# The loops of projection, finish and filter, written out with constants in place of loop registers

### What is the reference?

```python
# third block: a linear layer trained while it runs, over 12544 tokens of 256 channels, 8 heads of 32
xn = _ln(xf, ln_w, ln_b, EPS_OUT)                       # tokens, layer norm
XQ = _rope(heads(xn @ q_w.T), L)                        # projection
XK = _rope(heads(xn @ k_w.T), L)
XV = heads(xn @ v_w.T)
ttt_lr = jax.nn.sigmoid(jnp.einsum('bnkc,hdc->bhnkd', Xc, lr_w) + lr_b.reshape(1, NH, 1, 1, 1))
_, out = jax.lax.scan(step, (W1_0, b1_0), (chunk(XQ), chunk(XK), chunk(XV), eta.transpose(2, 0, 1, 3, 4)))
return _ln(out, post_w, post_b, EPS_IN) @ o_w.T         # finish
...
# fourth block: a 4 x 4 filter on each channel
out = jax.lax.conv_general_dilated(xr, w, window_strides=(1, 1), padding=((PAD0, PAD1), (PAD0, PAD1)), ...)
...
x = x + _L2_conv_ref(_gn(x), ...)
x = x + _L3_conv_ref(_gn(x), L3_conv_kernel)
```

### Which lines change?

`skewed` becomes a plain loop of the program that builds the kernel: all turns are written out, and the tile's number is a constant in every wait and address. The helpers lose their branch for register values, and `wait_apart`, which in the loop set a wait apart from the computing of its count, becomes a plain wait. The order of the stages in a turn and all operations stay as they are.

```diff
-def skewed(eng, stages, n, tail=0):
-    most = max(lag for lag, _ in stages)
-
-    def turn(i, m, odd):
+def skewed(stages, n):
+
+    for i in range(n + max(lag for lag, _ in stages)):
         for lag, stage in stages:
-            back = odd - lag
-            if not isinstance(i, int) or 0 <= i - lag < n:
-                stage(i - lag, back % 2, m + back // 2)
-
-    lead = (most + 3) // 2 * 2
-    for i in range(lead):
-        turn(i, i // 2, i % 2)
-    with eng.Fori(lead // 2, (n - tail) // 2) as m:
-        turn(2 * m, m, 0)
-        turn(2 * m + 1, m, 1)
-    for i in range(n - tail, n + most):
-        turn(i, i // 2, i % 2)
+            if 0 <= i - lag < n:
+                stage(i - lag, (i - lag) % 2, (i - lag) // 2)
 
 def reused(eng, sem, s):
-    if not isinstance(s, int) or s >= 2:
+    if s >= 2:
         eng.wait_ge(sem, s - 1)
 
 def stored(eng, sems, p, h, each=16):
-    if not isinstance(h, int) or h >= 1:
+    if h >= 1:
         eng.wait_ge(sems[p], h * each)
 
-def wait_apart(eng, done, sem, value):
-    if not isinstance(value, int):
-        eng.compute_val(value)
-        eng.wait_ge(done, 1)
-    eng.wait_ge(sem, value)
...
-                skewed(pool, [(5, target), (2, deviation), (3, rotate)], TILES)
+                skewed([(5, target), (2, deviation), (3, rotate)], TILES)
...
-                    wait_apart(dve, b_read, stat_done, s + 1)
+                    dve.wait_ge(stat_done, s + 1)
...
-                    wait_apart(dve, b_read, y_read, (s + 1) * 4)
+                    dve.wait_ge(y_read, (s + 1) * 4)
```

More of the change, by code:

```diff
@@ L675, in store_scan @@
                                  row[:, p, :, :].rearrange("p h r -> p (h r)")).then_inc(row_stored[p], 16)
-                skewed(sp, [(4, store_q), (5, store_scan)], TILES)
+                skewed([(4, store_q), (5, store_scan)], TILES)
                 for p in range(2):
@@ L752, in features @@
                     nc.scalar.copy(kqT[:, p, :], pt[p][:]).then_inc(kqT_ready, 1)
-                skewed(act, [(4, rate), (0, normalise), (4, features)], TILES)
+                skewed([(4, rate), (0, normalise), (4, features)], TILES)
             @block.tensor
@@ L803, in turn_over @@
                     last.then_inc(t_done, 1)
-                skewed(pe, [(4, turn_over), (1, project)], TILES)
+                skewed([(4, turn_over), (1, project)], TILES)
             @block.vector
@@ L894, in second_halves @@
                     rotated(s, p, HD // 2).then_inc(tB_ready, 1)
-                skewed(dve, [(2, mean), (2, minus_variance), (2, variance), (4, scaled_keys), (2, keys_queries), (4, less_values),
+                skewed([(2, mean), (2, minus_variance), (2, variance), (4, scaled_keys), (2, keys_queries), (4, less_values),
                              (2, first_halves), (4, target_sums), (2, values_rates), (4, centre), (2, second_halves)], TILES)
@@ L1390, in later @@
         def later(s, n=1):
-            return not isinstance(s, int) or s >= n
+            return s >= n
         with nc.Block() as block:
@@ L1407, in load @@
                     sp.dma_start(q[:, p], k.q_dram[bass.ds(s * GT, GT)].rearrange("t p c -> p t c")).then_inc(q_loaded[p], 16)
-                skewed(sp, [(0, load)], STEPS)
+                skewed([(0, load)], STEPS)
             @block.gpsimd
@@ L1422, in heads @@
                                             ALU.mult).then_inc(zw_ready, 1)
-                skewed(pool, [(1, heads)], STEPS)
+                skewed([(1, heads)], STEPS)
             @block.scalar
@@ L1459, in norm @@
                                        t_ps[b][:].rearrange("p (a t) -> p a t", a=CT)[:, :, 0:n]).then_inc(t_read, 1)
-                skewed(act, [(2, deviation), (1, head_deviation), (2, norm), (0, squares)], STEPS)
+                skewed([(2, deviation), (1, head_deviation), (2, norm), (0, squares)], STEPS)
             @block.tensor
@@ L1498, in project @@
                             last.then_inc(y_done, 1)
-                skewed(pe, [(2, project)], STEPS)
+                skewed([(2, project)], STEPS)
             @block.vector
@@ L1562, in add @@
                                                            op0=ALU.add, op1=ALU.add).then_inc(y_read, 1)
-                skewed(dve, [(2, stats), (1, sums), (2, shifts), (1, heads), (4, block_stats), (3, add)], STEPS)
+                skewed([(2, stats), (1, sums), (2, shifts), (1, heads), (4, block_stats), (3, add)], STEPS)
 TAPS = 4
@@ L1614, in later @@
         def later(u, n):
-            return not isinstance(u, int) or u >= n
+            return u >= n
         with nc.Block() as block:
@@ L1626, in store @@
                     sp.dma_start(rows[t][:, bass.ds(s * STRIP, STRIP)], out[:, t, :]).then_inc(stored_x[t], 16)
-                skewed(sp, [(0, store)], CT * BLOCKS)
+                skewed([(0, store)], CT * BLOCKS)
                 for t in range(CT):
@@ L1646, in gather @@
                 def gather(u, t, s):
-                    last_strip = isinstance(s, int) and s == BLOCKS - 1
-                    lo = PAD0 if isinstance(s, int) and s == 0 else 0
+                    last_strip = s == BLOCKS - 1
+                    lo = PAD0 if s == 0 else 0
                     hi = SRC - 1 if last_strip else SRC
@@ L1668, in gather @@
                     move(BLOCKS - 1, 1, 0, SRC - 1).then_inc(src_ready, 1)
-                skewed(act, [(0, gather)], CT * BLOCKS, tail=2)
+                skewed([(0, gather)], CT * BLOCKS)
             @block.tensor
@@ L1697, in multiply @@
                             last.then_inc(o_done, 1)
-                skewed(pe, [(0, turn_over), (1, multiply)], CT * BLOCKS)
+                skewed([(0, turn_over), (1, multiply)], CT * BLOCKS)
             @block.vector
@@ L1732, in add @@
                         nc.vector.tensor_tensor(dst[:, :, b, :], img[:, :, b, :], filtered, ALU.add).then_inc(o_read, 1)
-                skewed(dve, [(0, pixels), (1, add)], CT * BLOCKS)
+                skewed([(0, pixels), (1, add)], CT * BLOCKS)
 INPUTS = {
```

### Where does the old version spend its time?

How to read it: one execution, slowest core, us unless ns; L and a number is a source line. 1 busy time by engine, 2 the same in 40 slices (tenths; PEclk the granted TensorE clock), 3 DMA queues, 4 the chain that set the end, 5 groups by cost and what they waited for, 6 DMA issues and landing times. The chain is left out here.

```text
span 3187.4 us, 127292 instructions
## 1 busy us (share of the span) xinstructions
PE 2188.0 (69%) x49112; PEld 1615.4 (51%) x49112; DVE 2727.1 (86%) x10562; ACT 1358.3 (43%) x4849; POOL 1101.6 (35%) x1329
## 2 busy tenths in 40 slices
PE   1000000477777679999999999999999999556689
PEld 0000000344444457776667776677676777423379
DVE  6999999799999868888888888888888888699966
ACT  5101100255555445555555555555555555344455
POOL 0000000178888733333333333333333333234300
PEclk8555555799999955555555555555555555576789
DMA  4000000133333322222222222222222222232212
GB/s 167 0 0 0 0 0 0 70 129 135 135 135 135 142 45 46 46 46 45 47 44 46 46 46 46 44 46 46 45 46 46 44 46 45 71 115 92 69 65 104
DMA packets 379976, 197.15 MB, mean 62 GB/s; under 512 B 260016, under 2 KB 349368, under 8 KB 378296
## 3 DMA queue, kind: packets, MB, share of 16 engines
q1 hardware_dynamic: 378216, 189.41, 21.3%
q10 hardware_dynamic: 1232, 0.39, 0.1%
HBM read 98.14 MB, written 91.52 MB: 60 GB/s over the span
## 5 line engine op out<-in xcount | busy, mean ns | idle before, releaser
L1045 POOL TENSOR_TENSOR scan_lhs<-scan_raw_sb,scan_pair_mask 128x128 f32<-128x128 f32 x392 | 170.4, 456 | 1006.9 <-ACT scan_raw_sb L1084 1006.9
L1107 ACT ACTIVATE scan_sc_root<-scan_st 128x1 f32<-128x1 f32 x784 | 159.0, 203 | 615.1 <-DVE scan_st L1311 610.8
L1185 PE MATMUL scan_z_ps<-scan_grad,scan_lhs_scaled 32*32 32x32 f32 x6264 | 301.8, 246 | 115.9 <-DVE scan_grad L1328 92.9
L1037 POOL TENSOR_SCALAR scan_kq_blocks<-scan_kq_compact,constants 128x256 f32<-128x256 f32 x392 | 359.4, 932 | 9.2 <-DMA scan_kq_compact<-dram_kq_features 9.2
L764 PE MATMUL ps_qk<-constants,proj_w_nat 128*128 128x128 f32 x8 | 2.2, 434 | 499.8 <-DMA proj_b_row<-in_ttt_b_dram 499.8
L1191 PE MATMUL scan_w_ps<-scan_grad,scan_lhs_scaled 32*64 32x32 f32 x6264 | 341.8, 300 | 0.0
L1117 ACT ACTIVATE scan_lhs_scaled<-scan_lhs,scan_sc_rq 128x128 f32<-128x128 f32 x784 | 315.1, 402 | 23.8 <-DVE scan_sc_rq L1316 14.2
L460 DVE SCALAR_TENSOR_TENSOR pool<-pool,limits 128x12768 f32<-128x12768 f32 (+2 forms) x24 | 322.1, 13422 | 2.4 <-POOL pool L398 1.6
L1185 PEld LDWEIGHTS scan_z_ps<-scan_grad,scan_lhs_scaled 32*32 32x32 f32 x6264 | 190.9, 140 | 248.9 <-DVE scan_grad L1328 237.5
L1309 DVE CUSTOM_DVE_ANT_0 scan_sc_y<-scan_z_ps,scan_g_lr 128x32 f32<-128x32 f32 x784 | 150.3, 192 | 169.5 <-PE scan_z_ps L1185 149.6
L1191 PEld LDWEIGHTS scan_w_ps<-scan_grad,scan_lhs_scaled 32*64 32x64 f32 x6264 | 237.2, 199 | 50.1
(11 more groups left out here) (294 smaller groups left out, 5707.7 us busy)
## 6 DMA issues: line engine op xcount, KB each, us to landing
dram_scan_rows<-proj_row SPq DMA_DIRECT2D x98, 272.0 KB, 2.1
scan_rows<-dram_scan_rows SPq DMA_DIRECT2D x784, 34.0 KB, 2.1
dram_kq_features<-proj_kqT SPq DMA_DIRECT2D x98, 256.0 KB, 2.1
scan_kq_compact<-dram_kq_features SPq DMA_DIRECT2D x196, 128.0 KB, 2.4
image<-in_x_dram SPq DMA_DIRECT2D x8, 1568.0 KB, 19.9
dram_q_tokens<-proj_qk_rotated SPq DMA_DIRECT2D x98, 128.0 KB, 1.7
dram_scan_outputs<-scan_zbar SPq DMA_DIRECT2D x784, 16.0 KB, 1.6
fin_z<-dram_scan_outputs SPq DMA_DIRECT2D x14, 896.0 KB, 5.1
```

Of the source, the lines that this page charges most:

```text
L1037: nc.gpsimd.tensor_scalar(kqE[:, p, :, :, j // 2, j % 2, :], kqc[:, j // 2, :, p * CH:(p + 1) * CH, :], k.chan_head[:, j % 2:j % 2 + 1], N ...
L1185: last = nc.tensor.matmul(out[rows_of(r)], pairs[rows_of(r)], grads[rows_of(r)], start=False, stop=True)
```

### What were the times without the change?

| what | before |
|---|---|
| median of 3 runs | 3191.93 us (3188.84 to 3193.99) |
| profiled execution, own time | 3189.16 us |
| its span | 3187.4 us |
| busy over the span | TensorE 69%, VectorE 86%, ScalarE 43%, GpSimd 35% |

### Faster or slower?

New time over old: 1.0209, so slower.

The kernel became slower: 3258.45 us (median of 4 runs, 3257.74 to 3258.84) against 3191.3 us before. The ratio is 1.0209, with a 95% interval of 1.0194 to 1.0225: slower by about 2%, well clear of the spread of the runs. The profiled execution has a span of 3256.4 us, 69.0 us more than the 3187.4 us of before.

A forecast was written before the change was run, and what follows sets the result against it. Projection was taken to be bound by VectorE and GpSimd's once-per-tile ring: 90 turns x (5.77 - 4.98) = 71 us, finish and filter zero. 3191.9 + 71 = 3263 us, rounded down to 3262, range 3245 to 3285.

The forecast's parts named there:

- What bounds projection: Projection's loops: no engine is full; VectorE and GpSimd hand work over once per tile and set the pace.
- the part of the range kept for the clock: Wider upper side of the range, to 3285 us, because a longer turn could cost TensorE its full clock.
- The turns already written out at both ends of the loop: GpSimd's turns 0 to 7 and from 98 in projection: 5.78 and 5.77 us, against 4.98 in the loop.
- How the order costs time: Projection: VectorE's L885 takes 1.49 us, not 0.41; L866 comes 1.1 us later and GpSimd waits 1.42 us for it.
- GpSimd's constants alone do this: Projection's lead: VectorE was already in its own loop there, so GpSimd's constants alone give the longer turn.
- The sum, 90 turns x 0.79 us = 71 us: Projection: 90 turns x (5.77 - 4.98) = 71 us more, on the path that sets the end.
- nothing from finish and filter: Finish loops 8 of 14 turns, filter about 24 of 28; both counted as zero, VectorE and TensorE running without gaps.
- The way to the other side: Projection: all engines on constants, L885 slips in ahead, 90 x 0.23 = 21 us less, 3171 us; chance of faster 0.04.

### Why was the prediction right?

The main cause of the 67 us: in projection, constants take away a pause of 0.23 us that the loop made on GpSimd between its product with the cosine (L699 in the kernel before) and its rotation sum (L706). Without it the sum starts ahead of VectorE's first product with the sine (L885), which then takes 1.48 us in place of 0.41, and a turn, GpSimd's round from one target product (L711) to the next, takes 5.77 us in place of 4.98. With GpSimd's stream alone written out the kernel took 3256.57 us, with GpSimd's stream alone put back in its loop 3195.99 us, and with all written out and a 0.15 us memset in place of the pause 3193.47 us.

- **What bounds projection: GpSimd and VectorE, which hand work to each other in a ring once per tile.** Right. TensorE's granted clock fell to 0.91 over the 440 us from 640, a mean of its two levels (2.4 and 1.2 GHz), where it had been 1.00, and the mean of its 128x512 matmuls rose from 593 to 741 ns, yet 94 of 97 turns stayed at 5.75 to 5.78 us. TensorE had slack for it, and the part of the range kept for the clock wasn't used.
- **The turns already written out at both ends of the loop show the new pace.** Right. The two that were read, one at each end, took 5.78 and 5.77 us in the kernel before, and the turns of the kernel after take 5.77. The prediction came from that comparison within one trace; the removed instructions by themselves would have said the opposite.
- **How the order costs time: the sine product, if it comes second, ends only after the sum, and the centring (L866) that GpSimd waits for comes later by as much.** Right. In the good order the sine product, the head sums (L862) and the values (L879) run beside the rotation sum, and of that turn only the centring is left when the sum ends: it ends 0.28 us after it. In the bad order, in the turn of the kernel after that starts at 849.94, the product ends 0.28 us after the sum, at 854.57, and the other three, to the centring's end at 855.63, take a further 1.06 us. "The Trainium skill", page "SBUF — State Buffer", section "SBUF: two separate sides", says that VectorE and GpSimd take a shared port as an exclusive lock for a whole instruction, and that a VectorE operation with two inputs in on-chip memory meets it only against a GpSimd operation that reads there. The traces agree in the main: the sine product and the centring have two such inputs and end 0.28 us after the rotation sum when they come second, the head sums with one input take 0.41 us in either order, and the memset, which reads nothing, left the subtraction beside it (L858) at 0.82 us. One pair does not follow the rule: the scaled keys (L854) have two such inputs and the deviation (L694) reads there, yet keys that started 0.06 us after the deviation (658.21 and 658.15 in the rows below this list) took the same 0.42 us as keys that started first. So these traces do not show the lock as held for the whole of every instruction.
- **GpSimd's constants alone do this.** Nearly: they brought 64.5 us by themselves, and every second turn then took 5.63 or 5.64 us, not 5.77. The turn read ahead of the loop, where VectorE was already in its own loop, happened to be of the longer kind. The constants of the other engines cost some more, 90 x (5.05 - 4.98) = 6 us in the turns' lengths. With GpSimd looping and the others written out all looped turns took 5.04 to 5.06 us; before, every second one took 4.91 or 4.92. The rows below this list show where.
- **The sum, 90 turns x 0.79 us = 71 us, and nothing from finish and filter.** Projection's turns grew by 70.5 us. The time rose by 67 us, 4 us less than forecast. Of these 4 us, 2 are no error of the sum: the two profiled spans differ by 69.0 us, and the profiled execution of before was 2.1 us under the median of its kernel. In these two traces finish came out 1.0 us shorter and filter 1.7, but that isn't shown to come from constants: with the same code in both stages, the kernel with the memset took 285.3 us for finish and 150.2 for filter, against 284.9 and 150.5 before.
- **The way to the other side, that with every engine on constants VectorE's product comes to lie ahead of the sum.** It did not come, and the traces show why. The subtraction (L858), which VectorE does just before the product, has two inputs in on-chip memory too and runs beside GpSimd's cosine product. In all six traces of this case, for each of the 86 tiles from 10 to 95, it ended 0.28 to 0.29 us after the cosine product, and the sine product started 0.20 to 0.21 us after the cosine product's end. So the order depends on how far behind the cosine product the sum starts: with constants 0.08 us, and it came first; in a register loop 0.31 or 0.32 us, and with the memset 0.26 us, and it came second. The memset's margin is 0.06 us.

The 0.13 us that every second turn of the kernel before saved lie at another meeting of the two engines. In its timeline, VectorE's scaled keys (L854) and GpSimd's deviation (L694) of two turns, first VectorE:

```profile
652.94 0.42 DVE L854 TENSOR_TENSOR proj_u<-proj_qk_rotated,proj_g_row 128x256 f32<-128x256 f32 x1
...
658.21 0.42 DVE L854 TENSOR_TENSOR proj_u<-proj_qk_rotated,proj_g_row 128x256 f32<-128x256 f32 x1
```

Then GpSimd of the same kernel:

```profile
653.10 0.68 POOL L694 TENSOR_TENSOR proj_st<-proj_st,proj_minus_half 128x1 f32<-128x1 f32 x1 [0.28 <-DVE proj_st L849]
...
658.15 0.55 POOL L694 TENSOR_TENSOR proj_st<-proj_st,proj_minus_half 128x1 f32<-128x1 f32 x1 [0.28 <-DVE proj_st L849]
```

When the scaled keys start first (652.94), the deviation takes 0.68 us; when they start after it (658.21), it takes 0.55 us. In the loop VectorE was late there in every second turn. With VectorE written out, and GpSimd looping or not, the deviation takes 0.68 us in 93 of 98 turns. That VectorE's own constants do this is read from the rows; VectorE's stream was not changed alone.

### What carries over to other kernels?

Before waits and register arithmetic are taken out of a ring of two engines, look at which of their operations can't run at the same time: an instruction that seems to cost nothing where it stands may be what settles the order of two such operations. Where a loop has turns written out at its ends, their length against the loop's is the first thing to read: here 5.77 us against 4.98, and 5.77 with all written out. If the order matters, it should be put down on purpose; a memset of 0.15 us as a pause cost less here than a semaphore (3193.47 against 3224.4 us), but it holds by 0.06 us only.

### What was not expected of the hardware?

Ordering the two engines by a semaphore was dear, and the semaphore itself was the small part. When GpSimd's rotation sum was made to wait for VectorE's sine product, the sum started 0.22 to 0.23 us after the product's end, and 0.84 us after the cosine product in place of 0.31 in the register loop. In the trace GpSimd's wait for the product ended within 0.04 us, and the rest passed while two more wait instructions, which stand between it and the sum, went by one after the other. The pause of the register loop is of the same kind: there a register instruction and three more instructions, most of them waits, stand between the cosine product and the sum and take 0.28 us, while with constants all but one of the separate wait instructions were over before the cosine product began.

TensorE's granted clock fell from 1.00 to 0.91 over the 440 us from 640, though its turns came 0.8 us further apart and it did 1220 matmuls in place of 1408. Its busy share went from 73% (319.26 of 440 us) to 75% (329.11 of 440 us), as its 128x512 matmuls took 741 ns on average in place of 593. Why the clock fell is not shown.
